# Making the attention rows of all four batches of group 0 in the prologue, from one load of xT

## What was changed

The pass for batch 0 alone (`first_rows_of`, `first_bias`, `first_columns`, `first_rows`, `first_dram` and its store, the 32-lane constants) is removed. The prologue runs the pass of group 0 instead. One load of 1 MB brings xT of all four batches; fp and its bias follow it on the same queue of SyncE instead of going out on ScalarE's, mats is loaded right after the small constants, and the load of batch 0's adjacency is issued once xT is there. Batch 0 still copies its columns into `first_cols` on VectorE; ScalarE copies the columns of the whole group in the prologue too.

```diff
@@ SyncE
-            sp.dma_start(xT_sb[0][:, 0, :], xT_v[:, 0, :]).then_inc(s_xT0, 16)
+            sp.dma_start(xT_sb[0][:], xT_v[:, 0:GROUP, :]).then_inc(s_xT[0], 16)
+            for n in range(2):
+                heads = slice(HALF * n, HALF * (n + 1))
+                sp.dma_start(fp_sb[:, heads, :], fp[:, heads, :]).then_inc(s_fp[n], 16)
+            sp.dma_start(fpb_row[:], fpb).then_inc(s_fpb, 16)
             sp.wait_ge(s_min, 1)
-            sp.dma_start(first_dram, first_rows[0:H, :]).then_inc(s_rst, 16)
+            sp.dma_start(rows_dram[0], rows[:]).then_inc(s_rst, 16)
             sp.wait_ge(s_rst, 16)
             spread(0, 0)
-            sp.dma_start(xT_sb[0][:, 1:GROUP, :], xT_v[:, 1:GROUP, :]).then_inc(s_xT[0], 16)
             spread(0, 1)
             sp.dma_start(x_in[0][:], x_v[0]).then_inc(s_x[0], 16)
-            sp.dma_start(mats_sb[:], mats).then_inc(s_mats, 16)
             sp.dma_start(x_in[1][:], x_v[1]).then_inc(s_x[1], 16)
...
-                if b == 0:
-                    sp.wait_ge(s_min, 2)
-                    sp.dma_start(rows_dram[0], rows[:]).then_inc(s_rst, 16)
@@ GpSimd
+            pool.wait_ge(s_xT[0], 16)
+            load_adj(0)
             pool.wait_ge(s_small, 16)
-            load_adj(0)
@@ ScalarE
             act.dma_start(small_sb[:], small).then_inc(s_small, 16)
-            for n in range(2):
-                heads = slice(HALF * n, HALF * (n + 1))
-                act.dma_start(fp_sb[:, heads, :], fp[:, heads, :]).then_inc(s_fp[n], 16)
-            act.dma_start(fpb_row[:], fpb).then_inc(s_fpb, 16)
+            act.dma_start(mats_sb[:], mats).then_inc(s_mats, 16)
...
-            act.wait_ge(s_cols, 1)
+            act.wait_ge(s_cols0, 1)
             act.activation(G[0][:, :, :, D], scaled(0)[1], ACT.Copy).then_inc(s_gcol0, 1)
+            copy_cols(0)
             for u in range(1, NC):
                 copy_proj(0, u)
...
-                        if h == 1:
-                            exp_rows(1)
...
-                        if h == 3:
-                            copy_cols(0)
@@ TensorE
             def spread_first(h):
                 if h == 1:
+                    pe.wait_ge(s_cols0, 1)
                     pe.wait_ge(s_cols, 1)
-                pe.matmul((ps_rows, ps_misc)[h][:], ident_lane[:, h:h + 1].broadcast_to([LANE, P]), first_rows[:],
+                pe.matmul((ps_rows, ps_misc)[h][:], ident[0:LANE, h:h + 1].broadcast_to([LANE, P]), rows[0:LANE, :],
                           start=True, stop=True).then_inc(s_C_ps, 1)
...
             warm_up()
             row_weights()
-            first_rows_of()
+            rows_of(0)
             folded_weights(0)
-            first_bias()
+            bias(0)
             folded_weights(1)
             proj(0, 0)
-            first_columns()
+            columns(0)
             spread_first(0)
...
-                        if h == 0:
-                            rows_of(0)
-                        if h == 1:
-                            bias(0)
...
-                        if h == 3:
-                            columns(0)
@@ VectorE
-            dve.tensor_copy(first_cols[:], ps_misc[:, P:2 * P].rearrange("p (c r) -> p c r", c=NC)).then_inc(s_cols, 1)
+            dve.tensor_copy(first_cols[:], ps_misc[:].rearrange("p (c r) -> p c r", c=NC)[:, :, 0:LANE]).then_inc(s_cols0, 1)
...
-                        if h == 0:
-                            max_rows(1)
-                        if h == 1:
-                            bias_rows(1)
-                        if h == 2:
-                            clamp_rows(1)
```

More of the change, by code:

```diff
@@ L53, in graph_attention_resnorm @@
         fp_sb = sb("fp", [P, H, D])
-        small_sb = sb("small", [P, P + 11 + 2 * LANE])
+        small_sb = sb("small", [P, P + 11])
         mats_sb = sb("mats", [P, 2, P])
@@ L63, in graph_attention_resnorm @@
         minus_half = small_sb[:, P + 7:P + 11]
-        ident_lane = small_sb[0:LANE, P + 11:P + 11 + LANE]
-        pick_lane = small_sb[0:LANE, P + 11 + LANE:P + 11 + 2 * LANE]
         ones = sb("ones", [P, 1])
@@ L81, in graph_attention_resnorm @@
         row_bias = [sb(f"row_bias{n}", [P, 1]) for n in range(2)]
-        first_rows = sb("first_rows", [LANE, N])
         rows = sb("rows", [P, N])
@@ L110, in graph_attention_resnorm @@
         result = [sb(f"result{n}", [P, NC, D]) for n in range(2)]
-        first_dram = nc.dram_tensor("first_dram", [H, N], F32, kind="Internal").ap()
         mean_dram = nc.dram_tensor("mean_dram", [2, GROUP, D], F32, kind="Internal").ap()
@@ L125, in graph_attention_resnorm @@
         s_mats = sem("matrices_loaded")
-        s_xT0 = sem("first_xT_loaded")
         s_xT = [sem(f"xT_group_loaded{n}") for n in range(2)]
@@ L154, in graph_attention_resnorm @@
         s_cols = sem("cols_ready")
+        s_cols0 = sem("first_cols_ready")
         s_xsum = sem("x_sum_ready")
@@ L215, in cols_count @@
         def cols_count(b):
-            return 1 if b == 0 else 2 + b // GROUP
+            return 1 + b // GROUP
         def head_out(h, cs):
@@ L231, in spread @@
                     heads = slice(0, FIRST) if part == 0 else slice(FIRST, H)
-                src = first_dram if b == 0 else rows_dram[(b // GROUP) % 2][LANE * (b % GROUP):LANE * (b % GROUP) + H, :]
+                src = rows_dram[(b // GROUP) % 2][LANE * (b % GROUP):LANE * (b % GROUP) + H, :]
                 flat = src[heads, :].unsqueeze(0).rearrange("a h n -> a (h n)")
@@ L252, in _ @@
                 group = b // GROUP + 1
-                if b == 0:
-                    sp.wait_ge(s_min, 2)
-                    sp.dma_start(rows_dram[0], rows[:]).then_inc(s_rst, 16)
                 if b < LAST:
-                    sp.wait_ge(s_rst, 16 * (2 + (b + 1) // GROUP))
+                    sp.wait_ge(s_rst, 16 * (1 + (b + 1) // GROUP))
                     if b > 0:
@@ L272, in _ @@
                 if b % GROUP == 1 and group < GROUPS:
-                    sp.wait_ge(s_min, 2 + group)
+                    sp.wait_ge(s_min, 1 + group)
                     sp.dma_start(rows_dram[group % 2], rows[:]).then_inc(s_rst, 16)
@@ L361, in _, with exp_rows @@
             act.dma_start(small_sb[:], small).then_inc(s_small, 16)
-            for n in range(2):
-                heads = slice(HALF * n, HALF * (n + 1))
-                act.dma_start(fp_sb[:, heads, :], fp[:, heads, :]).then_inc(s_fp[n], 16)
-            act.dma_start(fpb_row[:], fpb).then_inc(s_fpb, 16)
[L367 to L376, removed]
+            act.dma_start(mats_sb[:], mats).then_inc(s_mats, 16)
+            def exp_rows(group):
+                act.wait_ge(s_bias, group + 1)
+                if group > 0:
+                    act.wait_ge(s_rst, 16 * group)
+                    act.wait_ge(s_cols_ps, group)
+                    act.wait_ge(s_C_ps, EARLY)
+                act.activation(rows[:], ps_rows[:], ACT.Exp, bias=row_bias[group > 0][:], scale=row_scale).then_inc(s_exp, 1)
             def copy_cols(group):
-                act.wait_ge(s_cols_ps, group + 2)
+                act.wait_ge(s_cols_ps, group + 1)
                 act.activation(cols[group % 2][:], ps_misc[:].rearrange("p (c r) -> p c r", c=NC),
@@ L385, in sum_x @@
                     act.wait_ge(s_xT[(b // GROUP) % 2], 16 * (b // GROUP // 2 + 1))
-                    if b == 0:
-                        act.wait_ge(s_xT0, 16)
                     if b >= 2 * GROUP:
@@ L405, in copy_proj @@
                 act.wait_ge(s_proj_ps, UNITS * b + u + 1)
-                if u == (b == 0):
+                if u == 0:
                     act.wait_ge(s_cols, cols_count(b))
@@ L478, in _ @@
                         if h == 4:
-                            exp_rows(group + 1)
+                            exp_rows(group)
                         if h == 7:
@@ L535, in output_constant @@
                           start=True, stop=True).then_inc(s_const_ps, 1)
[L537 to L540, removed]
             def spread_first(h):
                 if h == 1:
+                    pe.wait_ge(s_cols0, 1)
                     pe.wait_ge(s_cols, 1)
-                pe.matmul((ps_rows, ps_misc)[h][:], ident_lane[:, h:h + 1].broadcast_to([LANE, P]), first_rows[:],
+                pe.matmul((ps_rows, ps_misc)[h][:], ident[0:LANE, h:h + 1].broadcast_to([LANE, P]), rows[0:LANE, :],
                           start=True, stop=True).then_inc(s_C_ps, 1)
             def rows_of(group):
-                pe.wait_ge(s_exp, group + 1)
                 if group == 0:
+                    pe.wait_ge(s_wrows, 1)
+                else:
+                    pe.wait_ge(s_exp, group)
                     pe.wait_ge(s_w, NC)
@@ L556, in rows_of @@
                 m.then_inc(s_rows_ps, 1)
[L558 to L562, removed]
             def bias(group):
-                pe.wait_ge(s_rmax, group + 2)
-                pe.wait_ge(s_cols, group + 1)
+                pe.wait_ge(s_rmax, group + 1)
                 if group == 0:
```

(44 more changed lines are left out.)

## What the kernel has to compute

```python
feat_proj = (feats @ fc_w + fc_b).reshape(bs, n, HEADS, dim).transpose(0, 2, 1, 3)
q = feat_proj @ q_w + q_b
k = feat_proj @ k_w + k_b
logits = q + jnp.swapaxes(k, -1, -2)
masked = logits + (1.0 - adj_mat[:, None]) * NEG
masked = jax.nn.leaky_relu(masked, negative_slope=0.01)
attn = jax.nn.softmax(masked, axis=-1)
out = attn @ feat_proj
out = out.transpose(0, 2, 1, 3).reshape(bs, n, HEADS * dim)
out = out @ fp_w + fp_b + feats
# sigmoid(out), and then:
x = _layernorm(x + gnn, axis=-1)
```

## Baseline

| | before |
|---|---|
| median of 3 runs | 602.29 us (601.53 to 602.42) |
| profiled execution, its time | 602.71 us |
| its span | 600.9 us |
| granted TensorE clock, mean | 0.997 |
| TensorE (PE) busy | 591.0 us, 98% of the span |
| PE share of the chain that ended last | 98% |
| VectorE (DVE) busy | 536.9 us, 89% |
| ScalarE (ACT) busy | 327.8 us, 55% |
| GpSimd (POOL) busy | 62.3 us, 10% |
| mean DMA rate | 97 GB/s |

### Profiler output for the unedited kernel

How to read it: one execution, slowest core, us unless ns; L and a number is a source line. 1 busy time by engine, 2 the same in 40 slices (tenths; PEclk the granted TensorE clock), 3 DMA queues, 4 the chain that set the end, 5 groups by cost and what they waited for, 6 DMA issues and landing times.

```text
span 600.9 us, 12216 instructions
## 1 busy us (share of the span) xinstructions
PE 591.0 (98%) x4468; PEld 518.0 (86%) x4468; DVE 536.9 (89%) x1201; ACT 327.8 (55%) x1146; POOL 62.3 (10%) x69
## 2 busy tenths in 40 slices
PE   9999999999999999999999999999999999999994
PEld 5688979889898898989889898898989889898994
DVE  3996998989989899898989989899898989989696
ACT  2476357562655637655563645666465563655533
POOL 5301020110202002020100202002020200100001
PEclk9999999999999999999999999999999999999998
DMA  5936334053263412434044342402434042050001
GB/s 148 257 126 264 53 71 159 18 91 121 54 228 54 143 34 54 158 63 168 17 95 171 52 158 49 165 34 54 159 53 159 24 101 96 10 159 1 19 2 35
DMA packets 34203, 58.25 MB, mean 97 GB/s; under 512 B 1736, under 2 KB 26712, under 8 KB 32096
## 3 DMA queue, kind: packets, MB, share of 16 engines
q1 hardware_dynamic: 24672, 47.34, 22.8%
q0 software_dynamic: 8896, 9.45, 10.4%
q10 hardware_dynamic: 576, 0.69, 0.3%
HBM read 60.59 MB, written 5.27 MB: 110 GB/s over the span
## 4 chain that ended last, share of the span: by engine, by line
PE 98%; DVE 1%; ACT 0%; issue 0%; POOL 0%; POOLq 0%; DVEq 0%
PE ps_head L613 76%; PE ps_proj L608 19%; PE ps_rows L554 1%; PE ps_misc L511 1%; PE ps_proj L520 0%; PE ps_head L528 0%; PE ps_misc L585 0%; PE ps_misc L593 0%; DVE acc L910 0%; DVE acc L815 0%; ACT G L410 0%; PE ps_misc L545 0%; PE ps_rows L540 0%; PE ps_rows L545 0%; POOL rstd L356 0%
## 5 line engine op out<-in xcount | busy, mean ns | idle before, releaser
L613 PEld LDWEIGHTS ps_head<-G,W 128*128 128x128 f32 x4096 | 468.3, 192 | 35.0 <-issue 33.8
L613 PE MATMUL ps_head<-G,W 128*128 128x129 f32 x4096 | 470.8, 275 | 0.6 <-ACT G L410 0.6
L778 DVE SCALAR_TENSOR_TENSOR W<-C_bc,cols,adj 128x512 f32<-128x512 f32 x480 | 339.0, 768 | 0.1
L420 ACT ACTIVATE z<-ps_head,row_inv 128x128 f32<-128x128 f32 x508 | 144.9, 369 | 250.9 <-DVE row_inv L796 250.9
L410 ACT ACTIVATE G<-ps_proj,cols 128x128 f32<-128x128 f32 x480 | 130.8, 408 | 0.0
L608 PE MATMUL ps_proj<-V,xT 128*128 128x512 f32 x256 | 121.7, 596 | 0.0
L807 DVE TENSOR_TENSOR acc<-z,acc 128x512 f32<-128x512 f32 x111 | 75.9, 684 | 0.1
L608 PEld LDWEIGHTS ps_proj<-V,xT 128*128 128x128 f32 x256 | 43.4, 191 | 32.2 <-issue 30.3
L346 POOL TENSOR_TENSOR rstd<-var_eps,small 128x4 f32<-128x4 f32 x15 | 15.5, 1031 | 478.0 <-DVE var_eps L838 478.0
L793 DVE TENSOR_SCALAR row_sum<-ps_head 128x4 f32<-128x4 f32 x127 | 20.0, 157 | 39.6 <-PE ps_head L613 39.3
L796 DVE RECIPROCAL row_inv<-row_sum 128x4 f32<-128x4 f32 x127 | 22.6, 178 | 4.4
(11 more groups left out here) (82 smaller groups left out, 105.9 us busy)
## 6 DMA issues: line engine op xcount, KB each, us to landing
C_bc<-rows_dram SPq DMA_DIRECT2D x15, 1536.0 KB, 8.5
adj<-in_adjT POOLq DMA_DIRECT2D x16, 512.0 KB, 5.8
C_bc<-rows_dram SPq DMA_DIRECT2D x15, 512.0 KB, 5.1
x_in<-in_x SPq DMA_DIRECT2D x16, 256.0 KB, 2.8
out<-result SPq DMA_DIRECT2D x15, 256.0 KB, 2.4
xT<-in_xT SPq DMA_DIRECT2D x3, 1024.0 KB, 10.6
C_bc<-first_dram SPq DMA_DIRECT2D x1, 1024.0 KB, 8.0
rows_dram<-rows SPq DMA_DIRECT2D x4, 256.0 KB
```

The source lines that it names most:

```text
L420: a = act.activation(z[h % 2][:, ic, :], head_out(h, slice(0, D))[:, ic // 2, ic % 2, :], ACT.Copy, scale=row_inv[h % 2][:, ic:ic + 1])
L613: return pe.matmul(ps_head[n % 2][:, ic // 2, o:o + COLS], W[n % NP][:, jc, ic * P:(ic + 1) * P], G[(n // H) % 2][:, jc, n % H, :], start= ...
L778: dve.scalar_tensor_tensor(out=W[n % NP][:, jc, :], in0=C, scalar=t_cols[:, jc, h:h + 1], in1=adj[b % 3][:, jc, :], op0=ALU.max, op1=ALU.m ...
```

## Forecast, written ahead of the run

TensorE, 98% of the chain, was taken to set the end from about 19.7 us on: 602.3 - 1.55 (work removed) + 0.1 (wider operations) + 0.3 (later load) = 601.15, predicted as 601.2 us, range 600.4 to 602.6.

## Measured

The edit hardly moved the run time (+0.14%).

| | before | after |
|---|---|---|
| median of 22 runs | 602.50 us (601.53 to 603.83) | 603.06 us (602.50 to 605.17) |
| ratio to before, 95% interval | | 1.0014 (1.0008 to 1.0021) |
| profiled execution, its time | 602.71 us | 603.00 us |
| its span | 600.9 us | 601.2 us |
| TensorE busy | 591.0 us | 589.1 us |

The account below looks back on a forecast made before the run.

Parts of the forecast that it names:

- What TensorE sheds: TensorE's stream in batch 0: row matmuls (0.99 us), bias matmul (0.12) and four wide transposes (0.44) leave, 1.55 us together.
- What the prologue gives back: Prologue: wide forms cost about 0.1 us more, in the transposes only; waiting for the larger load costs 0.3 us on average.
- over partitions at once: Prologue: reductions and exponentials run across partitions together, so four batches cost hardly more than one; only transposes grow, about 0.1 us.
- Neither is on the path: VectorE and ScalarE lose work too, but neither sets the end; no time was counted for them.
- Adjacency and the first broadcast: Prologue loads and store: adjacency lands near 14 to 15 us, over a microsecond hidden; first broadcast 1 to 2 us later.

## Review

### Why the prediction was wrong

Forecast were 601.2 us with a range up to 602.6; measured were 603.06 us, slower than before by 0.14% (0.08 to 0.21%). The main cause: VectorE was held by GpSimd in two places of the changed kernel, together worth about 2.2 us, where the kernel before had lost little. With the bias terms of GpSimd held back until the clamp and the residual addition of batch 2 made well before the weights at 60 us, the changed kernel took 600.84 us against 603.06, a ratio to before of 0.9977 (0.9968 to 0.9986).

- **What TensorE sheds: right.** 1.55 us of row, bias and transpose work left its stream, and 0.64 us of its projections' time, which had not been counted, went too, 0.35 of it waits for ScalarE. At 51 us TensorE was 0.73 us ahead of the kernel before, in spite of a start 1.48 us later.
- **What the prologue gives back: mis-sized.** Forecast were 0.1 us for wider operations and 0.3 us for the later load; measured were 1.48 us. The load cost 0.49 us, and the transposes grew by 0.30 us, or by 0.14 where the clamp was short. The largest part is a term that the sum did not have: the clamp took 1.38 us instead of 0.41, and 0.59 us of that showed. fp now lands after xT, so GpSimd starts its bias terms 2.66 us later and the clamp comes only 0.49 us later, in the midst of them. The step that failed is that the prologue's work on VectorE and ScalarE costs the same for four batches, since it runs "over partitions at once": true for the width, as the clamp takes 0.41 us on 128 partitions later on, but the step left out what GpSimd would be doing at the new time. With the bias terms held back alone, the clamp took 0.43 us and the kernel 601.98 us.
- **"Neither is on the path", of VectorE and ScalarE: wrong.** In the changed kernel the chain that ended last runs through VectorE from 59.5 to 79 us; VectorE is busy for 13.79 of 14 us from 70 to 84 in either kernel. A chain of TensorE at 98% told that TensorE was busy, not that VectorE had slack. At 60 us VectorE's weights collide with GpSimd's adjacency issue and residual addition: 3.46 us for four chunks before, 4.48 after, 2.71 undisturbed. VectorE came 0.73 us earlier and GpSimd 0.29 us later, so the chunks ended 0.29 us later, and TensorE's lead of 0.73 us became a lag of 0.30 at 83 us that lasts to the end. GpSimd did not move up with the rest because its store of the mean took 1.00 us longer to land; with the wait of before it would have come 0.71 us earlier and most of the lead would have been kept (an estimate from these two waits). With that collision alone taken away the changed kernel took 601.76 us, a gain of 1.30; the kernel before, relieved of the same collision, took 602.26 us, ratio 0.9993 (0.9984 to 1.0002), 0.30 us below the 602.56 measured beside it: it had lost little there, since its VectorE came later to the weights. Between the changed kernel without both collisions, 600.84 us, and the kernel before without the one at 60 us, 602.26, lie 1.4 us, near the 1.15 that the forecast had promised. That they agree is in part luck: the two intervals still touch, and the kernel before kept a collision in its prologue that the changed one does not have, a copy of two columns that took 1.78 us beside GpSimd's bias terms.
- **Adjacency and the first broadcast: right.** Forecast was adjacency at 14 to 15 us, late but hidden. It landed near 14.6 us, and the weights began at 15.12, right after the work before them. With the bias terms held back they did wait for adjacency, 0.42 us, and TensorE's stream lost nothing by it. The store of 256 KB held up nothing that TensorE waited for.

VectorE's delays have the form of a block: a disturbed weight chunk took 2.49 us instead of 0.74 and ended 0.55 us after GpSimd's addition did. Chunks that read their rows from PSUM took 0.74 us each while GpSimd was adding. The Trainium skill, SBUF — State Buffer, "Who interferes with whom", says that a VectorE instruction with two inputs in SBUF contends with a GpSimd instruction that reads SBUF, over ports that it calls an exclusive lock; the weights here agree, with 2.49 us against 0.74, and 0.74 us for the form with a PSUM input. That sentence does not cover the clamp, which has one input; that GpSimd held it is shown by the run with the bias terms held back. Nor do the records say which engine came first: the chunk of 2.49 us began 0.65 us ahead of the addition, during GpSimd's adjacency issue.

Not settled is why the store of the mean landed later, although its rows were ready 0.72 us earlier. GpSimd waited 2.35 us for these 2 KB, against 1.35 before, and 2.53 to 2.73 in the three edited forms of the changed kernel; in the kernel before it was 1.69 with the collision at 60 us taken away, and 4.83 in a form of it that made the mean late, behind a load of x. No run took that apart, so the cause of the second loss is shown as far as the collision and open as to why GpSimd was late for it.

### What to carry to other kernels

Before giving the bottleneck engine less work, look in the stretch behind it for the engine that is next: a window where another engine is busy for 98% of the time, as VectorE was here, can cap the gain. And when a change moves a load, ask which engines' work moves with it and what it will lie beside then; VectorE and GpSimd working in SBUF at the same time is a cost that the old trace shows where it did little harm, and that can move to where it hurts. In the kernel before, thirteen of the 512 weight chunks took 1.5 to 2.1 us instead of 0.74, and a copy of two columns ran beside GpSimd's bias terms in the prologue for 1.17 us; in the changed kernel, where GpSimd starts later, it took 0.16:

```profile
7.80 1.17 DVE L723 COPY c_parts<-small 128x2 f32<-128x2 f32 x1
```

```profile
7.49 0.16 DVE L687 COPY c_parts<-small 128x2 f32<-128x2 f32 x1
```

The clamp's 0.54 us before, 0.41 undisturbed, was such a sign as well.

### What the runs showed of the hardware

- A VectorE instruction that waits for GpSimd counts as busy: the waits of the chunk of 2.49 us and of the clamp of 1.38 us lie inside their recorded durations, so a busy share of 89% is partly waiting. A maximum far above the median of one line (414/414/1384 ns) is what gives it away.
- In all thirteen disturbed weight chunks of the trace before, and in all thirteen after, the chunk ended 0.55 to 0.56 us after GpSimd's addition, for example 62.28 after 61.73 us, whenever it had started. The clamp ended 0.27 and 0.28 us after GpSimd's.
- Row matmuls of four batches onto 32 partitions each took as long as one batch's, 1.06 and 1.05 us.
